# Narrow heads: the steps of 256 and 128 columns of scores share one step and its banks

## The diff under test

The step of 128 columns goes into the banks of the step of 256 columns, at columns 256 to 383, both for the maxima (`bs`, `i == 1`) and for the transposed scores (`bt`, `j == 2`). A rank then has three steps of each kind. One mask matmul of 256 columns covers both diagonal tiles of a bank. VectorE makes the two reductions of a bank one after the other; ScalarE takes one exponential of 384 columns a bank, and the last two products with v both wait for it.

```diff
@@ -256,13 +256,13 @@
 def narrow_heads(r, scores):
 
 
-    s = scores + [[]] * (T - len(scores))
-    out = s[0] + [("bt", r, 0)] + s[1] + [("bt", r, 1), ("bp", r, 0)] + s[2] + [("bt", r, 2), ("bp", r, 1)]
-    return out + s[3] + [("bt", r, 3), ("bp", r, 2), ("bp", r, 3), ("oe", r)]
+    s = scores + [[]] * (T - 1 - len(scores))
+    return (s[0] + [("bt", r, 0)] + s[1] + [("bt", r, 1), ("bp", r, 0)] + s[2]
+            + [("bt", r, 2), ("bp", r, 1), ("bp", r, 2), ("bp", r, 3), ("oe", r)])
 
 
 def scores_of(r):
-    return [[("bs", r, i)] for i in reversed(range(T))]
+    return [[("bs", r, i)] for i in reversed(range(1, T))]
 
 
 def flat(parts):
@@ -292,7 +292,7 @@
 PROJECTED = projections()
 LOOP = ([("ln",)] + PROJECTED[:6] + [("gr",)] + PROJECTED[6:7] + [("x1t",)] + PROJECTED[7:9] + [("q1",), ("k1",)]
         + PROJECTED[9:10] + [("v1",), ("bs", 0, 3)] + PROJECTED[10:11] + [("bs", 0, 2)] + PROJECTED[11:]
-        + [("bs", 0, 1), ("bs", 0, 0), ("bn", 0)] + NARROW + narrow_heads(3, []) + [("bo", 2)]
+        + [("bs", 0, 1), ("bn", 0)] + NARROW + narrow_heads(3, []) + [("bo", 2)]
         + wide_heads({**SPLIT, 1: [("bo", 3), ("rt", 0)], 3: [("ot",), ("rt", 2)], 5: [("y1",), ("rt", 4)]}) + EXPERT)
 
 
@@ -710,13 +710,20 @@
                     for g in range(RANKS):
                         rows = slice(32 * g, 32 * g + 32)
                         nc.tensor.matmul(banks[g][:, 0:nk], qz1[rows, r, i * P:(i + 1) * P], kz1[rows, r, 0:nk],
-                                         start=True, stop=False)
+                                         start=True, stop=False, skip_group_check=True)
+                    if i == 1:
+                        for g in range(RANKS):
+                            rows = slice(32 * g, 32 * g + 32)
+                            nc.tensor.matmul(banks[g][:, 2 * P:3 * P], qz1[rows, r, 0:P], kz1[rows, r, 0:P],
+                                             start=False, stop=False, skip_group_check=True)
+                    tiles = 2 if i == 1 else 1
                     for g in range(RANKS):
-                        ring.steps.done(nc.tensor.matmul(banks[g][:, i * P:nk], identb[:, :], maskc[:, :],
-                                                         start=False, stop=True), (*key, g))
+                        own = banks[g][:, i * P:(i + tiles) * P].rearrange("p (t n) -> p t n", t=tiles)
+                        ring.steps.done(nc.tensor.matmul(own, identb[:, :], maskc[:, :].unsqueeze(1).to_broadcast([P, tiles, P]),
+                                                         start=False, stop=True, skip_group_check=True), (*key, g))
                 elif kind == "bn":
                     r = at[0]
-                    pe.wait_ge(maxed_b.sem, maxed_b.value(it, ((r, 0), RANKS - 1)))
+                    pe.wait_ge(maxed_b.sem, maxed_b.value(it, ((r, 1), RANKS - 1)))
                     settle(pe, passed)
                     turn4(it, key, lambda t: nm[:, r % 2, t, :])
                 elif kind == "bt":
@@ -728,10 +735,17 @@
                     for g in range(RANKS):
                         rows = slice(32 * g, 32 * g + 32)
                         nc.tensor.matmul(banks[g][:, 0:N - j * P], kz1[rows, r, j * P:(j + 1) * P], qz1[rows, r, j * P:N],
-                                         start=True, stop=False)
+                                         start=True, stop=False, skip_group_check=True)
+                    if j == 2:
+                        for g in range(RANKS):
+                            rows = slice(32 * g, 32 * g + 32)
+                            nc.tensor.matmul(banks[g][:, 2 * P:3 * P], kz1[rows, r, 3 * P:N], qz1[rows, r, 3 * P:N],
+                                             start=False, stop=False, skip_group_check=True)
+                    tiles = 2 if j == 2 else 1
                     for g in range(RANKS):
-                        ring.steps.done(nc.tensor.matmul(banks[g][:, 0:P], maskc[:, :], identb[:, :],
-                                                         start=False, stop=True), (*key, g))
+                        own = banks[g][:, 0:2 * tiles * P].rearrange("p (t n) -> p t n", t=tiles)[:, :, 0:P]
+                        ring.steps.done(nc.tensor.matmul(own, maskc[:, :], identb[:, :].unsqueeze(1).to_broadcast([P, tiles, P]),
+                                                         start=False, stop=True, skip_group_check=True), (*key, g))
                 elif kind == "bp":
                     r, j = at
                     if j == 0:
@@ -740,11 +754,11 @@
                     if at == (0, 0):
                         pe.wait_ge(copied.sem, copied.value(it, ("v1",)))
                         settle(pe, passed)
-                    pe.wait_ge(exped_b.sem, exped_b.value(it, (at, RANKS - 1)))
+                    pe.wait_ge(exped_b.sem, exped_b.value(it, ((r, min(j, 2)), RANKS - 1)))
                     settle(pe, passed)
                     for g in range(RANKS):
                         last = nc.tensor.matmul(acc[32 * g:32 * g + 32, j * P:N], v1a[:, j, 4 * g + r, :],
-                                                pb[:, j % 2, g, 0:N - j * P],
+                                                pb[:, j % 2, g, 0:N - j * P] if j < 3 else pb[:, 0, g, 2 * P:3 * P],
                                                 start=(j == 0), stop=(j == T - 1), skip_group_check=True)
                     if j == T - 1:
                         outs.done(last, ("oe", r))
@@ -856,9 +870,9 @@
                     copied.done(nc.scalar.copy(v1a[:, :, :, 0:E1], ps), key)
                 elif kind == "bt":
                     r, j = at
+                    columns = slice(0, N - j * P if j < 2 else 3 * P)
                     for g in range(RANKS):
-                        exped_b.done(nc.scalar.activation(pb[:, j % 2, g, 0:N - j * P], full(it, (*key, g))[:, 0:N - j * P],
-                                                          ACT.Exp), (at, g))
+                        exped_b.done(nc.scalar.activation(pb[:, j % 2, g, columns], full(it, (*key, g))[:, columns], ACT.Exp), (at, g))
                 elif kind == "oe":
                     outs.wait(act, it, key)
                     evicted.done(nc.scalar.copy(oz[:, at[0] % 2, :], acc[:, :]), key)
@@ -1043,8 +1057,12 @@
                     r, i = at
                     for g in range(RANKS):
                         col = 32 * g + E1 * ((r + 1) % RANKS)
-                        maxed_b.done(V.tensor_reduce(nm[:, r % 2, i, col:col + 1], full(it, (*key, g))[:, 0:(i + 1) * P],
-                                                     AX.X, ALU.max, negate=True), (at, g))
+                        scores = full(it, (*key, g))
+                        last = V.tensor_reduce(nm[:, r % 2, i, col:col + 1], scores[:, 0:(i + 1) * P], AX.X, ALU.max, negate=True)
+                        if i == 1:
+                            last = V.tensor_reduce(nm[:, r % 2, 0, col:col + 1], scores[:, 2 * P:3 * P], AX.X, ALU.max,
+                                                   negate=True)
+                        maxed_b.done(last, (at, g))
                 elif kind == "bn":
                     r = at[0]
                     augmented.done(V.tensor_tensor(qz1[:, r, :], full(it, key)[:, :], qz1[:, r, :], ALU.add), key)
```

## The computation

```python
# x: [1, 512, 128] after a layer norm; 16 heads of 8
q, k, v = split_heads(x @ Wq.T), split_heads(x @ Wk.T), split_heads(x @ Wv.T)
scores = einsum("bhcd,bhsd->bhcs", q, k) / sqrt(8)
scores = where(key_position <= query_position, scores, most_negative)
out = einsum("bhcs,bhsd->bhcd", softmax(scores), v)      # then @ Wo.T
```

## Baseline

| what | value |
|---|---|
| time, median of 3 | 4819.39 us (4807.9 to 4819.74) |
| profiled execution: its own time, its span | 4816.27 us, 4814.5 us |
| PE busy | 4430.3 us (92%), 67892 matmuls |
| DVE busy | 3261.6 us (68%) |
| ACT busy | 2771.7 us (58%) |
| POOL busy | 2213.3 us (46%) |
| narrow heads of one sample, 637.90 to 702.60 | 64.70 us; PE busy 52.90, DVE 30.96, ACT 26.11; granted clock 1.00 |

### Its profile

One profiled execution on the slowest core, in us unless ns is written; L12 is line 12 of the kernel. 1 busy time (PEld: TensorE's weight loads), 2 busy tenths in 40 slices (PEclk: granted clock), 3 DMA queues, 4 the chain that ended last, 5 costly groups with the idle time before them and its releaser, 6 DMA issues. The chain is left out here.

```text
span 4814.5 us, 175611 instructions
## 1 busy us (share of the span) xinstructions
PE 4430.3 (92%) x67892; PEld 2572.6 (53%) x67892; DVE 3261.6 (68%) x5741; ACT 2771.7 (58%) x5609; POOL 2213.3 (46%) x2020
## 2 busy tenths in 40 slices
PE   7888888888879999999999999999999999999995
PEld 4445444544435555555555555555555555555553
DVE  4545545564547777777777777777777777777772
ACT  4534544454346666666666666666666666666663
POOL 0000000000046666666666666666666666666661
PEclk9999999999889999999999999999999999999997
DMA  1000000000011111211122111211122111221112
GB/s 37 8 6 8 6 6 6 8 6 4 3 50 50 47 46 46 68 47 46 46 58 57 45 47 44 64 47 49 43 60 54 46 47 46 59 55 47 46 46 62
DMA packets 144909, 188.53 MB, mean 39 GB/s; under 512 B 34151, under 2 KB 66298, under 8 KB 144250
## 3 DMA queue, kind: packets, MB, share of 16 engines
q1 hardware_dynamic: 144250, 178.39, 13.7%
HBM read 29.39 MB, written 4.19 MB: 7 GB/s over the span
## 5 line engine op out<-in xcount | busy, mean ns | idle before, releaser
L1318 POOL TENSOR_TENSOR cs<-cs 128x512 f32<-128x512 f32 x768 | 979.5, 1276 | 575.5 <-DVE cs L1629 571.9
L1445 PE MATMUL psum<-wqkv,xw 128*128 128x512 f32 x2304 | 1191.8, 609 | 31.4 <-POOL xw L1355 24.9
L1629 DVE TENSOR_TENSOR cs<-psum,rots 128x1024 f32<-128x1024 f32 x768 | 938.2, 1222 | 298.3 <-PE psum L1445 252.8
L1327 POOL TENSOR_TENSOR qk<-cs,rn 128x512 f32<-128x512 f32 x768 | 776.4, 1042 | 338.5 <-ACT rn L1511 284.2
L1527 ACT ACTIVATE sq<-psum 128x512 f32<-128x512 f32 x768 | 458.8, 597 | 656.7 <-DVE cs L1629 643.6
L1353 POOL MEMSET qTl<- 128x2048 f32 x1 | 1.8, 1804 | 1352.6 <-POOLq L498 1352.6
L1590 DVE TENSOR_REDUCE ss<-sq 128x8 f32<-128x512 f32 x768 | 520.1, 677 | 6.8
L1396 PEld LDWEIGHTS psum<-pT,vw 64*64 64x64 f32 x18624 | 401.5, 135 | 196.2 <-issue 195.9
L1450 PEld LDWEIGHTS psum<-ident,qk 128*128 128x128 f32 x3088 | 353.0, 141 | 265.1 <-issue 153.6
L1450 PE MATMUL psum<-ident,qk 128*128 128x128 f32 x3088 | 445.2, 278 | 48.8 <-DVE state L1663 31.5
L1445 PEld LDWEIGHTS psum<-wqkv,xw 128*128 128x128 f32 x2304 | 368.6, 190 | 195.4 <-issue 170.7
(11 more groups left out here) (200 smaller groups left out, 6969.3 us busy)
## 6 DMA issues: line engine op xcount, KB each, us to landing
vw<-vl SPq DMA_DIRECT2D x768, 128.0 KB, 2.4
vw<-vl SPq DMA_DIRECT2D x672, 64.0 KB, 2.0
wqkv<-in_wqkv SPq DMA_DIRECT2D x42, 256.0 KB, 3.7
wol<-in_wol SPq DMA_DIRECT2D x7, 512.0 KB, 4.4
w1l<-in_w1l SPq DMA_DIRECT2D x7, 341.0 KB
xin<-in_x SPq DMA_DIRECT2D x9, 256.0 KB, 2.8
xr<-in_x SPq DMA_DIRECT2D x8, 256.0 KB, 3.4
sums<-sumout SPq DMA_DIRECT2D x8, 256.0 KB, 2.3
```

The source lines that it names most:

```text
L1318: summed_rot.done(nc.gpsimd.tensor_tensor(own, own, halves(cs[:, t % 2, j, 1, :])[:, :, ::-1, :], ALU.add), at)
L1327: rotated.done(nc.gpsimd.tensor_tensor(qk[:, j, :].rearrange("p (h c) -> p h c", c=EL), cs[:, t % 2, j, 0, :].rearrange("p (h c) -> p h c" ...
L1445: last = nc.tensor.matmul(ps[:, :], xw[:, t * P:(t + 1) * P], wqkv[:, col:col + BANK], start=True, stop=True)
L1629: parts.done(V.tensor_tensor(cs[:, t % 2, j, :, :].rearrange("p i (h c) -> p i h c", c=EL), twice, by_head, ALU.mult), at)
```

## A guess before measuring

It took the narrow heads to be bound by TensorE's rounds of filling four banks and waiting for the first read, no engine full; 3 x 0.03 + 0.39 + 0.5, about 1.0 us a sample, gave 4819.4 + 8 = about 4827 us, range 4805 to 4842.

## On the chip

Run time stayed within half a per cent, down by 0.22%.

| | before | changed |
|---|---|---|
| time, median of 19 runs each | 4819.39 us (4806.59 to 4830.0) | 4809.26 us (4797.65 to 4820.88) |
| ratio, 95% interval | | 0.9978 (0.997 to 0.9987) |
| profiled execution: its time, its span | 4816.27, 4814.5 us | 4809.91, 4808.1 us |
| PE busy, matmuls | 4430.3 us, 67892 | 4411.5 us, 67636 |
| ACT busy, instructions | 2771.7 us, 5609 | 2761.8 us, 5481 |

The change takes 10 us away. The forecast was 4827 us, 8 us to the other side; the measured time lies inside its range of 4805 to 4842 us, but the sign is wrong.

A forecast was written before the change was run, and what follows sets the result against it.

The forecast's parts named there:

- the sign: Whole kernel: forecast slower, 4827 us against 4819.4; chances slower by over 0.3% 0.30, within 0.3% 0.54, faster 0.16.
- The path: Steady rank of the narrow heads: later first reads, third product waiting for exponentials, last product at 675.71 against 675.68.
- The step that failed: Shared step on TensorE: fills of 0.65 and 0.44 us to the masks, first bank ready 1.41 us after start, against 0.92.
- The two last products: End of a rank: third product starts 0.15 us behind the exponentials and takes 0.58, then the last product starts.
- +0.03 us a rank: Ranks 0 to 2: last product starts at 675.71 against 675.68, no gain; counted as 3 x 0.03 us a sample.
- Rank 3: Last rank, without scores beside its transposed step: ends at 702.02 against 701.63, a loss of 0.39 us.
- the turn of the maxima ahead of rank 0: Ahead of rank 0 it waits for VectorE's back-to-back reads; a shared step is ready 0.49 us later, about 0.5 added.
- The sum: Narrow heads: 3 x 0.03 + 0.39 + 0.5, about 1.0 us a sample, 8 us over eight samples.
- The other side: Narrow heads: short exponentials and semaphore rounds spared, third product 0.6 us sooner a rank, 4808 us; faster by over 0.3%: 0.16.

## Review

### Why the prediction failed on the sign

The steps of 256 and 128 columns of scores now share their banks, and the kernel takes 4809 us instead of 4819, where 4827 had been forecast.

**The path was right.** The prediction said that the narrow heads are bound by a round of fill (score matmuls into four banks), read of the first bank, next fill, and not by a full engine; that a shared step makes the first read later; and that the product with the third tile of v ends up waiting for ScalarE's exponentials. The trace of the changed kernel shows this wait, 0.71 us in every rank. With the exponentials of a bank split into 256 and 128 columns the wait grew to 0.96 us, and the narrow heads of a sample went from 62.6 to 63.6 us.

**The step that failed: the shared fill was priced at 0.65 + 0.44 us,** so the first bank at 1.41 us after the step's start; measured was 0.87 us for the fill, and 1.19 and 1.18 to the first read in the two shared steps. The 0.65 and 0.44 are the whole times of two steps, from the start of the scores to the start of the masks, and each holds a part that does not depend on columns. The trace before shows it: steps of 512, 384, 256 and 128 columns take 1.07, 0.86, 0.65 and 0.44 us, which is 0.21 a tile of 128 columns and 0.22 on top. The two larger sizes, with the products that follow them, in the timeline of TensorE of the kernel before:

```profile
663.85 1.14 PE L730 MATMUL psum<-qz,kz 32*128 32x512 f32 x8 [0.62 <-DVE nm L1046]
664.92 0.40 PE L733 MATMUL psum<-identb,maskc 128*128 128x128 bf16 x4
...
667.67 0.93 PE L730 MATMUL psum<-qz,kz 32*128 32x384 f32 x8 [0.48 <-DVE nm L1046]
668.53 0.40 PE L733 MATMUL psum<-identb,maskc 128*128 128x128 bf16 x4
668.86 1.07 PE L746 MATMUL psum<-pb,v1a 128*32 128x512 f32 x8
669.85 0.71 PE L712 MATMUL psum<-kz,qz 32*128 32x256 f32 x8
...
672.22 0.85 PE L746 MATMUL psum<-pb,v1a 128*32 128x384 f32 x8
673.00 0.50 PE L712 MATMUL psum<-kz,qz 32*128 32x128 f32 x8
...
676.04 0.66 PE L566 MATMUL psum<-ident,oz 128*128 128x128 f32 x4
```

A shared step pays the 0.22 once and takes 0.87 us, not 1.09. This happens twice on the path of a rank. The two last products were added up in the same way, 0.58 + 0.36 = 0.94 us; together they take 0.78 us (676.13 to 676.91). Products of 512, 384 and 128 columns took 0.99, 0.78 and 0.36 us before (the last from 675.68 to 676.04), so a group of products has a fixed 0.15 of its own. So the prediction was short by 0.22 + 0.22 + 0.16 = 0.60 us a rank. It forecast +0.03 us a rank; measured was 15.31 to 14.74 us, -0.57.

So the main cause of the gain is that a shared step and a shared group of products pay these fixed parts of TensorE once and not twice, which outweighs the later reads: with the fixed parts counted twice, a rank comes out level with the one before. It was tested on the fills: with the mask matmuls put back between the two fills of a shared step, and banks, reads and order kept, the two fills took 1.09 us again, the narrow heads of a sample went from 62.6 to 66.5 us (a second group of masks is in this too) and the time to 4856 us. The fixed part of the products was read from the traces and not tested by itself. The 0.22 us lie at the changes between matmuls on 32 rows and mask matmuls on all 128. The Trainium skill, page "TensorEngine Tiling (Array Packing)", section "Key Properties", says that a change of the tiling mode drains TensorE. The trace agrees in that the fixed part comes where the mode changes, but no run here separates a drain from other costs of the change. For the 0.22 us none separates it from the change between fp32 and bf16 matmuls either, which comes at the same places; the 0.15 us of the products is there too where the matmuls in front and behind are fp32 (675.68 to 676.04).

**Rank 3, which has no next rank's scores beside it, and the turn of the maxima ahead of rank 0** were forecast at +0.39 and +0.5 us. Measured was 0.0 (8.29 before, 8.30 after) and +0.28 (8.37 before, 8.65 after): the same 0.22 is missing ahead of rank 0, and 0.22 + 0.16 in rank 3.

**The sum.** Forecast: 3 x 0.03 + 0.39 + 0.5, about +1.0 us a sample, +8 us. Measured at full granted clock: 3 x (-0.57) + 0.0 + 0.28, about -1.4 us a sample and -1.5 by the whole narrow heads of a sample (64.11 and 62.60 us), -12 us; the kernel took 10 us less. That the two are so close is in part luck, since the granted clock has a share that the forecast left out. The stretches at half clock add 1.4 us to the mean sample before and 2.4 and 1.8 us in two profiles of the changed kernel, 3 to 8 us more in eight samples; some us on the other side lie in work outside of the narrow heads, which the change leaves alone, and where they come from stays open.

**The other side** was named with its size, 0.6 us a rank and 4808 us, but with the wrong reason: less work for ScalarE and fewer semaphore rounds. The sum had already counted ScalarE's shorter work (1.64 us for four banks). With the maxima step alone shared, where ScalarE's work is what it was, the kernel took 4810 us, the whole gain. And with the masks back between the fills, where the semaphore rounds are those of the changed kernel, the narrow heads of a sample took 66.5 us, more than the 64.1 before the change.

**The two halves do not add up.** Scores for the maxima alone shared: 4810 us, and 62.3 us for the narrow heads of a sample at full clock. Transposed scores alone shared, with the maxima step of 128 columns ahead of the product with the third tile: 4797 and 61.15 us. Both: 4809 and 62.6 us. Each half gains by the fixed cost it drops, but the shared transposed step opens a wait for ScalarE, and the shared maxima step takes away the work that filled it: with the transposed scores alone shared there is no wait there, with both it is 0.71 us.

### What to carry to other kernels

Before adding up two steps from a trace, fit the durations of the sizes that the trace has: what remains at zero columns is paid once, not twice, when they are merged. And when a merge removes a step from the weave, look for the wait that this step was filling: here the better change merges one half only and puts the step that is left into the wait.

### What the runs showed of the hardware

On TensorE a group of four score products (eight recorded matmuls) on the four groups of 32 rows, between mask matmuls on the whole array, took 0.21 us for each 128 columns plus 0.22 us; groups of products took 0.15 us on top of their columns.

The granted clock fell to half (1.2 of 2.4 GHz) for stretches of 3 to 14 us within the narrow heads of the changed kernel, though TensorE's waits there were 2.2 us at most. The sample that lost most to it took 67.4 us against 62.6. The same kernel showed five and six lengthened samples of eight in two profiles, and the kernel before, whose waits there were 1.3 us at most, four. The Trainium skill, page "TensorE: Matmul & The Clock Gate", section "A second HAM failure mode: psum-queue depth-cycling", tells of a kernel that idles briefly and often between groups of matmuls as it goes round the PSUM banks, and whose clock moves between the two levels. This trace agrees, with waits of 0.4 to 0.7 us at most steps of four banks. That these waits bring it on is not shown: samples with the same waits also ran at full clock throughout.
